# Flamingo-like block on one core: score maxima one batch ahead, three buffers of stacked keys, a prologue cut to context 0

### What is the reference?

```python
q = split_heads(x @ Wq + bq)                    # 16 heads of 8
k, v = split_heads(ctx @ Wk + bk), split_heads(ctx @ Wv + bv)
weights = softmax(einsum('bhqd,bhkd->bhqk', q, k) * 8 ** -0.5)      # maximum over the 1500 keys is subtracted
out = einsum('bhqk,bhkd->bhqd', weights, v)
...
def bitnet_linear(x, W, b):                     # ternary weights, int8 activations
    w_scale = maximum(mean(abs(W)), 1e-5)
    qW = sign(W) * (abs(W) > 0.5 * w_scale)
    i_scale = maximum(max(abs(x)), 1e-8) / 127
    return (clip(round(x / i_scale), -128, 127) @ qW.T) * (w_scale * i_scale) + b
vis = bitnet_linear(ctx, W_d2v, b_d2v)
image_embeds = bitnet_linear(vis, W_img, b_img)
kv = bitnet_linear(image_embeds, W_att[i], b_att[i])     # i = 0, 1
```

### Which lines change?

The stacked keys get three buffers; the pieces of a batch are spread over the last four steps of two batches earlier and the first eight of the batch before, two a step (batch 1: three a step in batch 0). Keys are made three batches ahead. Of the contexts, only the first is needed for the first work; the others are loaded in between the stacks, and the first stack has a semaphore for each group of heads. Magnitudes are taken by 500 columns beside the attention of batches 0 to 3, and all feature matmuls move to batches 4 to 7. The matmul with the constant `negoff` that corrected every feature chunk becomes a 97th row of the weights; the one of every `kv` chunk goes into the bias of the eviction. The order of each engine in the loop is written by slot instead of by the common `pipeline`.

```diff
+        spare = sb("spare", [128, 3000])
+        keep = sb("keep", [128, 3 * TOK])
+        ks = [k[:, :].bitcast(F16).rearrange("r (g n) -> r g n", g=G)
+              for k in (arena[:, 0:3000], arena[:, 3000:6000], spare)]
+        qd = [sb(f"qd{p}", [98, QC], F16) for p in range(3)]
...
-        VALUES, KEYS, FEATURES, TURN = (0, 0, 1, 2), (5, 6, 7), (8, 9, 11), 10
-        PIECES = range(1, 9)
+        VALUES, KEYS, TURN = (0, 2, 4, 6), (5, 7, 9), 8
+        FEATURES = {4: (1, 3, 11), 5: (1, 3, 5, 7, 9, 11), 6: (1, 3, 5, 7, 9, 11), 7: (1, 2, 3, 4, 5, 6, 7, 8, 9)}
+        def pieces_at(b, t):
+            if t < TURN:
+                if b + 1 >= B:
+                    return []
+                return [(b + 1, 3 * t + i) for i in range(3)] if b == 0 else [(b + 1, 8 + 2 * t + i) for i in range(2)]
+            return [(b + 2, 2 * (t - TURN) + i) for i in range(2)] if b + 2 < B else []
...
         # SyncE
-            for n in range(B):
-                sp.dma_start(ctxf[0:DC, n, :], d_ctx[0:DC, n, :]).then_inc(S(f"ctx{n}_loaded"), 16)
-            def stack(n, p, reload):
-                sp.wait_ge(S("attended"), n + 1)
+            def stack(n):
                 sp.wait_ge(S("k2_ready"), n * NC + NC)
+                if n >= 3:
+                    sp.wait_ge(S("st_made"), (n - 2) * NT)
...
+            context(0, 1)
+            sp.dma_start(wa[:, half:], d_a[:, half:]).then_inc(S("wa_loaded"), 16)
+            context(1, 2)
+            stack(0)
+            context(2, 4)
+            stack(1)
+            shift(0)
+            stack(2)
+            context(4, 6)
+            context(6, 8)
+            for b in range(B - 1):
+                if b < 6:
+                    sp.dma_start(wb[...], d_b[...]).then_inc(S("wb_first" if b < 2 else "wb_loaded"), 16)
+                shift(b + 1)
+                if b + 3 < B:
+                    stack(b + 3)
...
         # TensorE, prologue
-            for n in range(1, B):
-                pe.wait_ge(S(f"ctx{n}_loaded"), 16)
+            def keys(n, c, bank):
+                pe.wait_ge(S(f"ctx{FROM[n]}_loaded"), 16)
+            # keys(0), query groups, then pieces of batch 0 with keys(1) and values(0) in between,
+            # turn_max(0), keys(2), values(1), scores(0)
...
         # TensorE, features and kv
-                        mm(PS[:, PB, 0:CW], T("d2v", 128)[0:DC], f16view(yq[p], CW * c, CW, DC), stop=False)
-                        mm(PS[:, PB, 0:CW], T("d2v", 128)[0:DC], negoff[0:DC, 0:CW], start=False)\
-                            .then_inc(S("vis_made"), 1)
+                mm(PS[:, R2, 0:CW], T("d2v", 128)[0:97], f16view(yq[n % 2], CW * (f % NC), CW, 97))\
+                    .then_inc(S("vis_made"), 1)
...
-                mm(PS[:, 5 + c, 0:CW], w, f16view(yq[n % 2], CW * c, CW), stop=False)
-                last = mm(PS[:, 5 + c, 0:CW], w, negoff[:, 0:CW], start=False)
+                last = mm(PS[:, 5 + c, 0:CW], w, f16view(yq[n % 2], CW * c, CW), stop=name == "kv")
+                if name == "img":
+                    last = mm(PS[:, 5 + c, 0:CW], w, negoff[:, 0:CW], start=False)
...
         # TensorE, loop
+            for b in range(B):
+                n, m = b + 1, b + 3
+                for t in range(NT):
+                    k = b * NT + t
+                    if k + 1 < B * NT:
+                        scores(k + 1)
+                    for of, i in pieces_at(b, t):
+                        piece(of, i)
+                    if t in KEYS and m < B:
+                        ...
+                        keys(m, c, R2)
+                    weighted(k)
+                    if t in VALUES and 1 <= b < B - 1:
+                        ...
+                        values(n, j, R2)
+                    if t == TURN and n < B:
+                        ...
+                        turn_max(n, R2)
+                    f = feature_at(b, t)
+                    if f is not None:
+                        ...
+                        features(f)
...
         # VectorE
-                if not attend:
-                    for n in range(3, B):
-                        magnitude(n)
+                    if b == 0 and t >= 8:
+                        magnitude(NC + t - 8)
+                    if b in (1, 2) and t < 7:
+                        magnitude(7 * b + t)
+                    if b == 3 and t < 3:
+                        magnitude(21 + t)
```

More of the change, by code:

```diff
@@ L138, in build @@
         mqp = fusb[:, 0:16 * SQ]
[L139 removed]
+        mqt = [spare[0:SQ, 512 * j:512 * j + 512] for j in range(BLK)]
         mqo = x2
         PS = ctx.enter_context(nc.psum_tensor("PS", [128, 8, 512], F32))
[L142 removed]
+        R0, R1, R2, STB, PVB = 0, 1, 2, 3, 7
         def wA(n, r=128):
@@ L278, in _, with shift @@
-            pipeline(sp, step)
+                        sp.dma_start(ks[n % 3][32 * slot:32 * slot + 32, g, :], k12[n % 2][32 * g:32 * g + 32, part, :])\
+                            .then_inc(stacked(n)[0] if n else S(f"first{g}"), 16)
+            def shift(n):
+                sp.wait_ge(S("mhl_ready"), n + 1)
+                if n >= 3:
+                    sp.wait_ge(S("st_made"), (n - 2) * NT)
+                for r in range(2):
+                    sp.dma_start(qd[n % 3][96 + r:97 + r, :].rearrange("o (a n) -> o a n", a=NB),
+                                 mhl[:, r, :]).then_inc(S("m_sent"), 16)
@@ L364, in _ @@
[L364 to L380, removed]
+            queries(1)
@@ new lines, in _ @@
+            queries(2)
+            for p in range(2):
+                link(pool.memset(yq[p][DC:DC + 1, :], MAGIC16))
+            pool.sem_inc(S("y_ones"), 1)
+            for b in range(B):
+                if b == 3:
+                    allmax("ctx")
+                    integers(0)
+                if b == 4:
+                    integers(1)
+                if b == 5:
+                    integers(2)
+                    integers(3)
+                if b == 6:
+                    integers(4)
+                    integers(5)
+                    allsum("sabs_rest", slice(1, 7))
+                if b == 7:
+                    integers(6)
+                    integers(7)
+                if b + 3 < B:
+                    queries(b + 3)
+                if b == 0:
+                    allsum("sabs_d2v", slice(0, 1))
@@ L410, in _ @@
         def _(act):
-            act.wait_ge(S("wa_loaded"), 16)
+            act.wait_ge(S("wa_first"), 16)
             act.activation(tg, wA("gates"), ACT.Tanh).then_inc(S("gates_ready"), 1)
[L413 to L419, removed]
@@ L421, in _, with keys_high @@
-            act.wait_ge(S("bqs_ready"), 1)
+            act.wait_ge(S("turn"), 1)
+            act.activation(turned[:, :], PS[:, PVB, :], ACT.Copy).then_inc(S("turned"), 1)
+            def keys_high(n, c, bank):
+                act.wait_ge(S("k_made"), n * NC + c + 1)
+                if n == 2:
+                    for g in range(G):
+                        act.wait_ge(S(f"first{g}"), 48)
+                elif n > 2:
+                    act.wait_ge(*stacked(n - 2))
+                act.activation(k12[n % 2][:, 0, CW * c:CW * c + CW], PS[:, bank, 0:CW], ACT.Copy)\
+                    .then_inc(S("k1_ready"), 1)
@@ new lines, in query_group, with values_out @@
+            def query_group(g):
+                act.wait_ge(S("q_made"), g + 1)
+                act.activation(qsel[:, g, :], PS[0:96, QBANK[g], :], ACT.Identity, bias=wA("bq", 96)[:, g:g + 1])\
+                    .then_inc(S("qh_ready"), 1)
+            def values_out(n, j, bank):
+                act.wait_ge(S("v_made"), n * 4 + j + 1)
+                if n >= 2:
+                    act.wait_ge(S("pv_made"), (n - 1) * NT)
+                act.activation(vs[n % 2][0:KT, 3 * j:3 * j + 3, :, 0:VW],
+                               PS[0:KT, bank, 0:384].rearrange("r (t g c) -> r t g c", t=3, g=VG),
+                               ACT.Copy).then_inc(S("v_ready"), 1)
@@ L465, in _ @@
-            pipeline(act, step)
+            for j in range(4):
+                values_out(0, j, V0BANK[j])
+            for c in range(NC):
+                keys_high(2, c, K2BANK[c])
+            for j in range(4):
+                values_out(1, j, V1BANK[j])
+            weights(0)
+            for b in range(B):
+                for t in range(NT):
+                    if b * NT + t + 1 < B * NT:
+                        weights(b * NT + t + 1)
+                    if t in KEYS and b + 3 < B:
+                        keys_high(b + 3, KEYS.index(t), R2)
+                    if t in VALUES and 1 <= b < B - 1:
+                        values_out(b + 1, VALUES.index(t), R2)
+                    if b == 3 and t == 10:
+                        act.wait_ge(S("colsum_made"), 1)
+                        act.activation(T("d2v", 128)[DC:DC + 1, :], PS[DC:DC + 1, R2, 0:128], ACT.Copy, scale=1.0 / OFF)\
+                            .then_inc(S("colsum_ready"), 1)
+                    if feature_at(b, t) is not None:
```

(181 more changed lines are left out.)

509 lines of the change are left out of this document (196 added, 313 removed).

### What did one profiled run look like?

One profiled execution on the slowest core, in us unless ns is written; L12 is line 12 of the kernel. 1 busy time (PEld: TensorE's weight loads), 2 busy tenths in 40 slices (PEclk: granted clock), 3 DMA queues, 4 the chain that ended last, 5 costly groups with the idle time before them and its releaser, 6 DMA issues.

```text
span 531.4 us, 8924 instructions
## 1 busy us (share of the span) xinstructions
PE 404.3 (76%) x3658; PEld 241.4 (45%) x3658; DVE 318.1 (60%) x581; ACT 218.0 (41%) x302; POOL 46.9 (9%) x54
## 2 busy tenths in 40 slices
PE   1576799999989999999896745478992578886470
PEld 0152665646465656565542323254651136664140
DVE  3847966767667676867839554624444236554427
ACT  1311336565656555565542333256630224441220
POOL 4040021011010202020003000100000000000000
PEclk9975579999999999999797777688997679998766
DMA  8910220505050504130000000000000000000000
GB/s 217 229 47 0 67 79 11 134 4 142 2 146 1 140 6 97 48 90 2 2 1 0 1 0 1 0 1 1 2 0 0 1 0 1 1 2 2 0 0 20
DMA packets 7098, 19.91 MB, mean 37 GB/s; under 512 B 2065, under 2 KB 2065, under 8 KB 7057
## 3 DMA queue, kind: packets, MB, share of 16 engines
q1 hardware_dynamic: 7058, 19.34, 14.6%
HBM read 9.83 MB, written 0.26 MB: 19 GB/s over the span
## 4 chain that ended last, share of the span: by engine, by line
PE 60%; DVE 15%; ACT 8%; DMA 7%; issue 5%; SPq 3%; POOL 1%; ACTq 0%; POOLq 0%; DVEq 0%
PE PS L589 57%; DVE mxp L1079 4%; DMA ctxf<-in_ctx 4%; ACT ctxf L469 3%; DMA arena<-k 2%; PE PS L922 2%; DVE sm L1046 2%; SPq L276 1%; SPq L264 1%; DVE o L1261 1%; DMA qd<-mhl 1%; PE PS L817 1%; SPq L254 1%; DVE sm L1292 1%; ACT yq L543 1%
## 5 line engine op out<-in xcount | busy, mean ns | idle before, releaser
L1079 DVE TENSOR_REDUCE mxp<-PS 112x1 f32<-112x500 f32 x192 | 121.8, 675 | 41.6 <-PE PS L589 41.5
L451 ACT ACTIVATE arena<-PS 125x896 f32<-125x896 f32 x96 | 86.7, 913 | 21.6 <-PE PS L589 21.1
L589 PE MATMUL PS<-arena,qd 96*112 96x500 f16 x192 | 77.7, 418 | 8.2 <-DVE mxp L1079 4.9
L589 PE MATMUL PS<-arena 125*32 125x112 f32 x1536 | 59.2, 274 | 1.6 <-ACT arena L451 0.9
L589 PE MATMUL PS<-qd,arena 98*125 98x224 f16 x384 | 56.5, 276 | 2.7 <-DMA qd<-mhl 2.7
L589 PEld LDWEIGHTS PS<-arena 125*32 125x32 f32 x1536 | 35.3, 113 | 33.5 <-issue 22.4
L589 PEld LDWEIGHTS PS<-qd,arena 98*125 98x125 f16 x384 | 44.3, 144 | 13.2 <-issue 4.8
L589 PEld LDWEIGHTS PS<-arena,qd 96*112 96x112 f16 x192 | 25.8, 135 | 38.6 <-DVE mxp L1079 23.2
L469 ACT ACTIVATE ctxf<-PS,wa,sm 128x1500 f32<-128x1500 f32 x16 | 25.6, 1599 | 39.7 <-PE PS L589 39.6
L589 PE MATMUL PS<-ctxf,wa 97*128 97x500 f32 x48 | 30.1, 722 | 13.1 <-DMA ctxf<-in_ctx 10.8
L589 PE MATMUL PS<-turned,wb 128*128 128x512 f32 (+1 forms) x80 | 33.1, 539 | 9.0 <-ACT tmp L567 3.3
(11 more groups left out here) (209 smaller groups left out, 518.4 us busy)
## 6 DMA issues: line engine op xcount, KB each, us to landing
arena<-k SPq DMA_DIRECT2D x96, 93.8 KB, 2.2
ctxf<-in_ctx SPq DMA_DIRECT2D x8, 562.5 KB, 15.7
wb<-in_b SPq DMA_DIRECT2D x6, 722.0 KB, 4.4
wa<-in_a SPq DMA_DIRECT2D x1, 463.5 KB, 3.5
x<-in_x SPq DMA_DIRECT2D x1, 256.0 KB, 2.8
qd<-mhl SPq DMA_DIRECT2D x16, 1.8 KB
out_x<-nat SPq DMA_DIRECT2D x1, 256.0 KB, 2.1
ctxf<-in_ctx SPq DMA_DIRECT2D x1, 46.9 KB
```

Source lines behind the costliest of these rows:

```text
L451: act.activation(pt[t % 3][0:KT, :].rearrange("r (k n) -> r k n", k=2), PS[0:KT, STB + 2 * (t % 2):STB + 2 * (t % 2) + 2, 0:448], ACT.Exp) ...
L589: return pe.matmul(out, lhsT, rhs, start=start, stop=stop, **kw)
L1079: dve.tensor_reduce(mxp[:, j:j + 1], PS[0:PAIR, piece_bank(j, attend), 0:CW], AX.X, ALU.max)\
```

### What were the times without the change?

| | |
|---|---|
| time, two runs | 533.60, 533.68 us |
| profiled execution, span | 531.4 us |
| PE busy | 404.3 us (76%) |
| DVE busy | 318.1 us (60%) |
| ACT busy | 218.0 us (41%) |
| GpSimd (POOL) busy | 46.9 us (9%) |
| chain that ended last | PE 60%, DVE 15%, ACT 8%, DMA 7%, issue 5% |
| PE busy in slices of 13.3 us, tenths | `1576799999989999999896745478992578886470` |
| granted PE clock in the same slices | `9975579999999999999797777688997679998766` |
| exponential of a step, ACT, 125x896, x96 | 913 ns each |
| reduction of a piece, DVE, 112x500, x192 | 675 ns each |

### What was expected?

The prediction took PE to bound the loop, busy 23.20 of 25 us. It summed 533.6 - 9 - 5 + 4 - 11 - 4 = 508.6 us and said 508, between 496 and 521 in 8 of 10 cases.

### Faster or slower?

The edit saved 6.5% of the run time.

The changed kernel takes 498.4 us (median; 492.1 to 499.5) against 533.6 us: ratio 0.935, 95% interval 0.930 to 0.940. Both kernels vary by some us from run to run, and the time goes with the mean granted clock, in the changed kernel from 492.1 us at 0.887 to 499.5 us at 0.873.

What follows compares the result with a forecast made beforehand.

Steps and rivals of the forecast that it cites:

- PE idles 2.0 us a batch, of which 1.5 go: 9 us in six batches: Loop: a third stack buffer and a shift sent four steps early remove most PE idle, 9 us gained.
- The negoff matmuls of the features give 5 us: Features: dropping their 24 negoff matmuls, 8.9 us busy but overlapped, gives back some 5 us.
- Nine evictions in batch 7 cost 4 us: Last part of the loop: nine feature evictions on ACT, which already sets the pace with exponentials, add 4 us.
- The prologue and batch 0 give 11 us; batch 0 ends near 81 us: Before and in batch 0: deferred magnitudes and earlier pieces end batch 0 near 81 instead of 91 us; 11 us gained.
- the work moved ahead of the first scores: Prologue: keys of batch 2 and values of batch 1 now precede the first scores, a counter-effect without its own figure.
- The magnitudes hold the chain for 8.12 us and cost nothing later: Prologue: magnitudes of five contexts delayed batch 1's pieces 8.12 us; beside the attention they cost nothing.
- The tail gives 4 us: After the loop: half of the 48 wide negoff matmuls go, 10.6 us busy, partly behind ACT; 4 us gained.
- The way to the other side: Loop: fixed slots, one spare bank make PE wait for DVE; low clock into batch 0; about 535 us; within 2% 0.09, slower 0.03.

### Why was the prediction right, and where it was not?

The forecast was 508 us (496 to 521) from 533.6; measured were 498.4 us. The direction and the range held; the gain was 35.3 us and not 25.6, and most terms were off in size.

**The main cause of the measured outcome** is that PE hardly stops in the loop any more. Batches 1 to 5 took 119.4 us instead of 137.6, half of the 35.0 us: PE's idle time in them fell from 8.6 to 1.7 us, its stops from 25 to 3, and its busy time from 128.9 to 117.8 us, in part because work was moved out of these batches. What makes this possible is the even pace at which PE hands score pieces to DVE. There are 24 a batch and two PSUM banks. Looking a batch ahead lets two of them stand in each of the twelve steps, and the trace shows no wait of PE for a maximum in these batches. In the changed kernel with three pieces a step in eight steps, one after the other, and nothing else altered, the time was 533.5 us: 35.1 us more, with 21.7 us of waits for maxima in five batches. With three a step interleaved with scores as in the old kernel, and a late shift, it was 518.0 us: 19.6 us more. These two runs show that the rest of the change needs this pace; they don't show that the old kernel lost so much by lacking it, for its waits for maxima were only 1.7 us in five batches. The rest of the gain is 3.5 us in batch 6, 8.4 us behind the loop and 5.2 us up to the end of batch 0.

**PE idles 2.0 us a batch, of which 1.5 go: 9 us in six batches.** This was the step that failed, in size. The idle of batches 1 to 6 (span less busy time) fell from 10.6 to 4.3 us, so 6.3 us. But the batches fell by 21.6 us. The idle read from the kernel before is no ceiling on what the new order can give, for the order also decides what other cuts are worth. With the 18 pairs of feature matmuls left out of the old kernel's batches 1 to 6, five batches gained 2.9 us for 7 us of work, and waits grew from 8.0 to 12.9 us. With PE's waits gone the moved features can count for their full time, about 5 us by issue (15 pairs of 0.49 us less nine singles of 0.23 us), but that part is worked out, not shown by a run. One set of keys fewer in batches 1 to 5 (three chunks of 0.83 us) is 2.5 us more; the prologue and batch 0 had paid for it. The waits for stacks, 2.1 us in five batches, went too; what a third buffer alone would have brought was not tried. That leaves about 3.4 of the 11.2 us by which PE's busy time fell. They fit the stops that are gone: a piece before a stop counts some 0.15 us more than one that another matmul follows, and there are 22 stops fewer. This is an estimate; what is shown is that with three pieces a step, interleaved, the same 1479 matmuls kept PE busy for 123.3 us in these batches and not 117.8.

**The negoff matmuls of the features give 5 us.** Too high. Put back, they made batches 4 and 5 together 1.2 us longer and batches 6 and 7 no longer, where PE idles for 2.7 and 1.5 us; one execution differs from another by nearly as much. In the sum worked out above, moving the feature matmuls out of batches 1 to 5 counts for about 5 us, halving them for little.

**Nine evictions in batch 7 cost 4 us.** They cost 0.2 us: 19.3 us instead of 19.1. ACT's busy time there rose from 12.8 to 16.4 us in nearly the same span, so it had that much room.

**The prologue and batch 0 give 11 us; batch 0 ends near 81 us.** It ended at 85.65 us instead of 90.81 us, 5.2 us earlier, with eight pieces and three key chunks more behind it. The pieces of batch 0 did begin near 22 us (21.6), but at half clock from 29 us on, and ended at 46.5 instead of 53.2 us. Against this, keys and values were made before the first scores, which took 8.4 us from the last maximum instead of 3.8 and so came only 2.0 us earlier. From there to its end batch 0 took 30.8 instead of 33.9 us. What failed here is the work moved ahead of the first scores, which the prediction named without a figure of its own.

**The magnitudes hold the chain for 8.12 us and cost nothing later.** The second half is right, the first was misread. They kept DVE for 8 us, but most of that passed while the first stack was on its way: they ran from 54.4 to 62.6 us, and the first piece of batch 1 started at 61.1 us, when its keys had landed. In the changed kernel they cost mostly through the clock. Put back at their old place in the changed kernel, they made PE wait 4.7 us, the granted clock fell to 1.2 GHz and stayed there for 34 us, and the kernel took 513.2 us, 14.8 us more. The old kernel without them had the rise of the clock at 64 instead of 74 us and the end of batch 0 5.6 us earlier in the trace, while the total (529.6 against 531.3 us) can't be told from no change.

**The tail gives 4 us.** It gave 8.4 us by the profiles, 7.5 of them between the end of the loop and the last expert. With the negoff matmuls of features and `kv` put back that stretch was 5.0 us longer, so the term was a little small; where the other 3.4 us came from was not tested.

**The way to the other side**, fixed slots that make PE wait for DVE, did not happen: no wait of PE for the spare bank shows in batches 1 to 5, and from 56 us on batch 0 ran at the full clock. The run with three pieces a step lost its time to waits for DVE as well, but at the two banks of the pieces; that its 533.5 us are near the 535 us that the prediction gave is luck.

That the total came within 10 us of the forecast is partly luck too: the prologue term was 6 us too large, the terms of the loop and the tail together 16 us too small.

### What carries over to other kernels?

Where one engine fills a few banks that another empties, count the pieces in each step and not the busy share of the batch: a third piece in a step with two banks held PE 0.6 us, seven times a batch, while DVE had four empty steps. Work an item further ahead until the same pieces can be dealt evenly. Judge a cut in work only together with the order that has to use it: in the order that waits, a pair of feature matmuls of 0.49 us was worth 0.2 us. Before a loop bound by PE, a single wait can cost three times its length through the clock (4.7 us of waiting, 14.8 us of time in one run), so reductions that nobody needs yet belong inside the loop, where DVE has room.

### What did the runs show of the hardware?

How soon the granted clock returned differed. With the magnitudes put back, PE was nearly idle from 56 to 60 us; the clock, 1.00 in that window, was 0.50 from 60 us on and stayed so until about 94 us, while PE was busy for 3.4 to 4.0 us of each 4 from 64 us on and stopped some 0.35 us for DVE in a step. With stacks that wait as with two buffers, PE stood idle for 5.0 us up to 199.88 us; it was then busy for all of the 4 us from 200 us on, at 0.50, and the clock was 0.83 in the next 4 us and 1.00 after. In the changed kernel PE was busy for 2.9 to 3.3 us of each 4 between 56 and 76 us, and the clock stayed at 1.00 all the time:

```profile
56.00:60.00 4.00, 2.88 (x42) 1.52 (x40) 3.32 (x6) 2.15 (x3) 0.00 (x0) 1.00 0.62 145
60.00:64.00 4.00, 3.07 (x41) 1.62 (x29) 2.83 (x5) 1.68 (x2) 0.00 (x0) 1.00 1.04 246
```

So PE's busy share alone doesn't tell which level a stretch has; a matmul counts for longer at half clock, so equal shares are not equal work either. Whether the short regular stops held the low level was not tested. The Trainium skill, page "TensorE: Matmul & The Clock Gate", Part 1, says that the gate follows how busy PE has lately been; the two falls behind idle stretches agree. The same part puts the loss from ramping up at under 1% of a typical kernel's span; here one wait cost 14.8 of 498 us, 3%, of which 4.7 us were the wait itself and the rest, some 10 us, an estimate, went with the low clock.
